# Turning the second product of the second feed-forward for twelve of sixteen expert passes

**Trace summary.** How to read it: one execution, slowest core, us unless ns; L and a number is a source line. 1 busy time by engine, 2 the same in 40 slices (tenths; PEclk the granted TensorE clock), 3 DMA queues, 4 the chain that set the end, 5 groups by cost and what they waited for, 6 DMA issues and landing times.

```text
span 289.6 us, 6333 instructions; the slowest of 8 cores (288.2 to 289.6 us)
## 1 busy us (share of the span) xinstructions
PE 268.9 (93%) x1987; PEld 207.3 (72%) x1987; DVE 205.6 (71%) x578; ACT 171.6 (59%) x424; POOL 78.4 (27%) x72
## 2 busy tenths in 40 slices
PE   7998796999999868799999699999999999999994
PEld 3742473445888656476887587787999899999994
DVE  0526686588688978999988786897565786555553
ACT  2566949799766664887758743668433433333430
POOL 2134036785556553531465220000000100000000
PEclk9999999799999999999999999999999999999999
DMA  6999300000000000000000000000000000000000
GB/s 153 295 320 346 118 2 0 0 2 2 1 2 0 2 2 0 1 2 2 2 1 1 2 0 3 0 2 1 2 2 0 3 32 5 2 3 0 1 2 36
DMA packets 2080, 9.81 MB, mean 34 GB/s; under 512 B 240, under 2 KB 384, under 8 KB 1536
## 3 DMA queue, kind: packets, MB, share of 16 engines
q1 hardware_dynamic: 2048, 9.41, 10.3%
HBM read 8.88 MB, written 0.52 MB: 32 GB/s over the span
## 4 chain that ended last, share of the span: by engine, by line
PE 74%; DVE 10%; ACT 5%; issue 5%; DMA 2%; POOL 1%; DVEq 0%; SPq 0%; ACTq 0%; POOLq 0%
PE ps L682 20%; PE ps L448 9%; PE ps L595 8%; PE ps L449 8%; PE ps L450 8%; PE ps L500 5%; PE ps L545 3%; PE ps L645 3%; PE ps L527 2%; DMA ctx_t<-ctxT 2%; DVE x L1004 2%; PE ps L634 2%; ACT kp L720 2%; PE ps L535 1%; PE ps L625 1%
## 5 line engine op out<-in xcount | busy, mean ns | idle before, releaser
L796 ACT ACTIVATE work<-ps 128x512 f32<-128x512 f32 x64 | 38.3, 601 | 61.2 <-PE ps L450 60.4
L682 PEld LDWEIGHTS ps<-w_sb,work 128*128 128x128 f32 x512 | 65.6, 191 | 7.5 <-issue 2.9
L682 PE MATMUL ps<-w_sb,work 128*128 128x128 f32 x512 | 67.1, 275 | 0.3 <-DVE x_in L1023 0.3
L1012 DVE SCALAR_TENSOR_TENSOR work<-work,ps 128x512 f32<-128x512 f32 x64 | 42.7, 681 | 21.3 <-ACT work L796 21.1
L1079 POOL TENSOR_TENSOR work<-work 128x512 f32<-128x512 f32 x32 | 40.9, 1278 | 37.1 <-ACT work L784 37.1
L1004 DVE SCALAR_TENSOR_TENSOR x<-ps,r,x 128x128 f32<-128x128 f32 x128 | 35.9, 343 | 5.5 <-PE ps L595 4.7
L595 PEld LDWEIGHTS ps<-w,work 128*128 128x128 f32 x256 | 32.0, 191 | 8.8 <-issue 7.6
L595 PE MATMUL ps<-w,work 128*128 128x128 f32 x256 | 35.3, 281 | 2.3 <-POOL work L1079 2.2
L781 ACT ACTIVATE work<-work 128x512 f32<-128x512 f32 x32 | 20.2, 632 | 23.4 <-DVE work L991 23.4
L1052 POOL TENSOR_TENSOR rs<-vv,minus_half 128x4 f32<-128x4 f32 (+1 forms) x8 | 9.7, 1216 | 87.6 <-DVE vv L867 87.0
L991 DVE TENSOR_SCALAR work<-ps,packed 128x512 f32<-128x512 f32 x32 | 23.8, 744 | 3.5 <-PE ps L450 3.4
(11 more groups left out here) (142 smaller groups left out, 461.0 us busy)
## 6 DMA issues: line engine op xcount, KB each, us to landing
work<-w SPq DMA_DIRECT2D x1, 2048.0 KB, 17.3
w_sb<-w SPq DMA_DIRECT2D x1, 2048.0 KB, 24.7
work<-w10T SPq DMA_DIRECT2D x1, 1024.0 KB, 10.6
w<-w20T SPq DMA_DIRECT2D x1, 1024.0 KB, 19.2
ex<-qk SPq DMA_DIRECT2D x1, 512.0 KB, 5.0
ctx_t<-ctxT SPq DMA_DIRECT2D x2, 256.0 KB, 8.4
x_in<-x SPq DMA_DIRECT2D x2, 256.0 KB, 9.0
pt<-vo SPq DMA_DIRECT2D x1, 512.0 KB, 7.9
```

The lines of the kernel that those rows point to most:

```text
L682: mm = pe.matmul(BANK[yb][:, P * s:P * s + P], s1[:, j % 4, P * s:P * s + P], w21_sb[:, j, :], start=(c == 0 and s == 0), stop=(c == C1 - ...
L796: act.activation(th1[:, j % 2, :], BANK[b], ACT.Tanh, scale=0.5).then_inc(th1_ready[t], 1)
L1012: dve.scalar_tensor_tensor(out=s1[:, j % 4, :], in0=th1[:, j % 2, :], scalar=1.0, in1=BANK[hb], op0=ALU.add, op1=ALU.mult).then_inc(free[h ...
```

**Starting point.**

| what | before |
|---|---|
| time, median of 3 runs | 291.08 us (290.94 to 292.4) |
| profiled execution, its own time | 291.21 us |
| its span on the slowest core | 289.6 us (all cores 288.2 to 289.6) |
| busy: TensorE, weight loads, VectorE, ScalarE, GpSimd | 268.9, 207.3, 205.6, 171.6, 78.4 us |
| mean granted TensorE clock, by core | 0.991 to 1.000 |
| y1 products (L682), x512 | 67.1 us busy, 275 ns each |
| Tanh of h1 (L796), x64 | 601 ns each |
| chain that ended last, TensorE's share | 74% |

**Reference program.**

```python
x = x + cross_attention_0(layernorm(x), ctx)          # 8 heads of 64
x = x + moe_0(layernorm(x))                           # 16 experts, top 4, width 128
x = x + cross_attention_1(layernorm(x), ctx, ctx)     # 16 heads of 8
# second feed-forward: 8 experts, top 2, width F = 512
weights = softmax(xn @ choice.T)
k_w, k_idx = top_k(weights, 2)
cw = sum(one_hot(k_idx, 8) * k_w[..., None], axis=-2)
for e in range(8):
    y = y + cw[:, e:e+1] * (silu(xn @ W1[e]) @ W2[e])
x = x + y
```

**Modification.** For experts 2 to 6 of tile 0 and 0 to 6 of tile 1 the second product is turned: the weight block is the stationary operand, and the 512 tokens of the activation move, in three float32r products. This needs the activation and the weights as high part and rest. ScalarE copies the high part of each chunk (hi1), GpSimd subtracts to get the rest (lo1; VectorE for one chunk of tile 1), and four steps (w21s) split the weights once. The output now has tokens along the columns, so the route weights are transposed (rT1), sent to DRAM and spread over all partitions by DMAs; VectorE multiplies and adds each expert's output into a transposed sum, and TensorE transposes that sum back once for each tile (aT). Five products that nobody reads are put in each of two more places of TensorE. Tile 1's output is stored in two halves. The residual stream is kept in one buffer for each tile (x_at), and the order table MERGE is new.

```diff
+TURNED = ((2, 7), (0, E1 - 1))
+LATE = 5
 UNREAD = (TILE, TILE, 2 * P)
 UNREAD_K0 = (2 * P, 2 * P)
 UNREAD_T3, UNREAD_H0, UNREAD_S1 = 4, 8, 5
+UNREAD_T2, UNREAD_K0_LATE = 5, 5
...
+def turned(j, t):
+    return TURNED[t][0] <= j // C1 < TURNED[t][1]
...
+def second_experts(t=0):
     steps = []
-    for j in range(E1 * C1 + 3):
+    for j in range(E1 * C1 + LATE):
         if j < E1 * C1:
             steps += [("h1", j)]
         if 0 <= j - 1 < E1 * C1:
             steps += [("s1", j - 1)]
-        if 0 <= j - 3 < E1 * C1:
-            steps += [("y1", j - 3)]
-            if (j - 3) % C1 == C1 - 1:
-                steps += [("acc1", (j - 3) // C1)]
-    return steps + [("store", 0)]
+            if turned(j - 1, t):
+                steps += [("hi1", j - 1)]
+        if 0 <= j - 2 < E1 * C1 and turned(j - 2, t):
+            steps += [("lo1", j - 2)]
+        for lag in (4, 3):
+            c = j - lag
+            if 0 <= c < E1 * C1 and lag == (4 if turned(c, t) else 3):
+                steps += [("y1", c)]
+                if t == 0 and c % C1 == C1 - 1:
+                    steps += [("acc1", c // C1)]
+        c = j - LATE
+        if t and c >= 0 and c % C1 == C1 - 1 and turned(c, t):
+            steps += [("acc1", c // C1)]
+        if t and j == E1 * C1 + 1:
+            steps += [("aT", 0)]
+    return steps + [("acc1", E1 - 1)] * t + [("aT", 0)] * (1 - t) + [("store", 0)]
...
+def lo_on_dve(j, t):
+    return t == 1 and j > 26
...
+        def wait_slot(eng, j, t, ring):
+            if nth(j, t) >= ring:
+                wait_y1_done(eng, j - ring, t)
+            elif nth(j, t) == ring - 1:
+                name, last, of_tile = ("h1", E1 * C1 - 1, 0) if t else ("h0", E0 - 1, 1)
+                wait_full(eng, banks_of(name, last, of_tile)[0], name, last, of_tile)
+            elif t:
+                wait_y1_done(eng, C1 * TURNED[0][1] - 1, 0)
+        def chunk_of(j, t):
+            return s1t[:, j % 6, :] if t else s1[:, j % 4, :]
+        def rest_of_s1(eng, j, t):
+            eng.wait_ge(hi_ready[t], nth(j, t) + 1)
+            wait_slot(eng, j, t, 2)
+            return eng.tensor_tensor(s1_lo[t][nth(j, t) % 2][:, :], chunk_of(j, t),
+                                     s1_hi[t][nth(j, t) % 3][:, :].bitcast(F32), ALU.subtract)
...
+                if name == "rT1":
+                    wait_emptied(sp, 0, name, j, t)
+                    sp.dma_start(r_rows[t:t + 1, :].rearrange("a (e n) -> (a e) n", n=TILE),
+                                 rT[t][0:E1, :]).then_inc(r_sent[t], 16)
+                    sp.wait_ge(r_sent[t], 16)
+                    if t:
+                        for i in range(E1 // 2):
+                            sp.dma_start(r_b[1][:, 2 * i:2 * i + 2, :].rearrange("p a n -> p (a n)"),
+                                         r_rows[1:2, 2 * TILE * i:2 * TILE * i + 2 * TILE].broadcast_to([P, 2 * TILE])
+                                         ).then_inc(r_spread[1][i], 16)
+                    else:
+                        spread(TURNED[0][0])
+                        spread(TURNED[0][0] + 1)
+                elif name == "acc1" and t == 0 and TURNED[0][0] <= j < TURNED[0][1] - 2:
+                    wait_emptied(sp, banks_of("y1", C1 * j + C1 - 1, t)[0], "y1", C1 * j + C1 - 1, t)
+                    spread(j + 2)
+                elif name == "store" and t == 0:
+                    wait_emptied(sp, banks_of("aT", 0)[0], "aT", 0, t)
+                    sp.dma_start(out[t], x_at[t][:, :, :]).then_inc(stored, 16)
+                elif name == "store":
+                    sp.wait_ge(half_done, 1)
+                    sp.dma_start(out[t][:, 0:2, :], x_at[t][:, 0:2, :]).then_inc(stored, 16)
                     wait_emptied(sp, banks_of("y1", E1 * C1 - 1, t)[0], "y1", E1 * C1 - 1, t)
-                    sp.dma_start(out[t], acc[t][:, :, :]).then_inc(stored, 16)
-            sp.wait_ge(stored, 16 * TILES)
+                    sp.dma_start(out[t][:, 2:4, :], x_at[t][:, 2:4, :]).then_inc(stored, 16)
...
+                    if (j, t) == (6, 1):
+                        unread_products(7, UNREAD_K0_LATE, A_hi, A_lo)
...
+                    elif (j, t) == (2, 0):
+                        unread_products(b, UNREAD_T2, A_hi, A_lo)
...
+                elif name == "aT":
+                    pe.wait_ge(acc_ready[t], TURNED[t][1] - TURNED[t][0] - 1)
+                    wait_free(pe, b, name, j, t)
+                    for n in range(SUBS):
+                        mm = pe.transpose(BANK[b][:, P * n:P * n + P], accT[t][:, P * n:P * n + P], ident[:, :])
+                    mm.then_inc(full[b], 1)
...
+                elif name == "y1" and turned(j, t):
+                    c = j % C1
+                    yb = banks_of(name, j - c + C1 - 1, t)[0]
+                    wait_lo(pe, j, t)
+                    if c == 0:
+                        wait_free(pe, yb, name, j + C1 - 1, t)
+                    pe.wait_ge(w21_split, j // W11 + 1)
+                    hi, lo = s1_hi[t][nth(j, t) % 3][:, :], s1_lo[t][nth(j, t) % 2][:, :]
+                    w_hi, w_lo = part_hi[j // W11][:, j % W11, :], part_lo[j // W11][:, j % W11, :]
+                    pe.matmul(BANK[yb], w_lo, hi, start=(c == 0), stop=False)
+                    pe.matmul(BANK[yb], w_hi, hi, start=False, stop=False)
+                    pe.matmul(BANK[yb], w_hi, lo, start=False,
+                              stop=(c == C1 - 1)).then_inc(full[yb] if c == C1 - 1 else y1_done[t], 1)
...
+                elif name == "hi1":
+                    wait_emptied(act, banks_of("h1", j, t)[0], "h1", j, t)
+                    wait_slot(act, j, t, 3)
+                    act.activation(s1_hi[t][nth(j, t) % 3][:, :], chunk_of(j, t), ACT.Copy).then_inc(hi_ready[t], 1)
+                elif name == "rT1":
+                    wait_full(act, b, name, j, t)
+                    act.activation(rT[t][0:E1, :], BANK[b][0:E1, :], ACT.Copy).then_inc(free[b], 1)
+                elif name == "w21s":
+                    if j == 0:
+                        act.wait_ge(prep_a, 5)
+                    last = (E0 // 2 - 1, E0 - 1, E0 - 1, E0 - 1)[j]
+                    wait_full(act, banks_of("h0", last)[0], "h0", last, t)
+                    act.activation(part_hi[j], w21_sb[:, W11 * j:W11 * j + W11, :], ACT.Copy).then_inc(w21_hi_done, 1)
...
+                elif name == "lo1" and lo_on_dve(j, t):
+                    rest_of_s1(dve, j, t).then_inc(lo_by_dve[t], 1)
...
+                elif name == "acc1" and turned(C1 * j, t):
+                    last = C1 * j + C1 - 1
+                    yb = banks_of("y1", last, t)[0]
+                    n = j - TURNED[t][0]
+                    wait_full(dve, yb, "y1", last, t)
+                    if t:
+                        dve.wait_ge(r_spread[t][j // 2], 16)
+                    else:
+                        dve.wait_ge(r_spread[t][j % 2], 16 * (n // 2 + 1))
+                    if n > 1:
+                        dve.wait_ge(acc_ready[t], n - 1)
+                    dve.tensor_tensor(added[t] if n else accT[t][:, :], BANK[yb], r_b[t][:, j if t else j % 2, :],
+                                      ALU.mult).then_inc(free[yb], 1)
+                    if n:
+                        if n == 1:
+                            wait_emptied(dve, banks_of("y1", last - C1, t)[0], "y1", last - C1, t)
+                        wait_emptied(dve, yb, "y1", last, t)
+                        dve.tensor_tensor(accT[t][:, :], accT[t][:, :], added[t], ALU.add).then_inc(acc_ready[t], 1)
+                elif name == "aT":
+                    if t == 0:
+                        wait_emptied(dve, banks_of("y1", E1 * C1 - 1, t)[0], "y1", E1 * C1 - 1, t)
+                    wait_full(dve, b, name, j, t)
+                    flat = x_at[t][:, :, :].rearrange("p s d -> p (s d)")
+                    dve.tensor_tensor(flat, BANK[b], flat, ALU.add).then_inc(free[b], 1)
...
+                        if t and s == 1:
+                            ins.then_inc(half_done, 1)
...
+                        wait_full(pool, banks_of("k0", H0 - 1)[0], "k0", H0 - 1, t)
+                    pool.wait_ge(w21_hi_done, j + 1)
+                    pool.tensor_tensor(part_lo[j], w21_sb[:, W11 * j:W11 * j + W11, :], part_hi[j].bitcast(F32),
+                                       ALU.subtract).then_inc(w21_split, 1)
+                elif name == "lo1" and not lo_on_dve(j, t):
+                    rest_of_s1(pool, j, t).then_inc(lo_by_pool[t], 1)
```

More of the change, by code:

```diff
@@ L177 @@
 STREAMS = ([of(t, attention(t)) for t in range(TILES)] + [of(t, first_experts()) for t in range(TILES)]
[L178 to L186, removed]
+           + [of(t, second_experts(t)) for t in range(TILES)] + [of(1, [("w21s", p) for p in range(SUBS)])])
+MERGE = ("000000000000000000000000000000000000001000100011101101100101110110011122222111111011222212121122"
+         "221112221211221222222222212222112222222212221222212222222211222201220202101031011301333333300333"
```

(124 more changed lines are left out.)

24 lines of the change are left out of this document (12 added, 12 removed).

**After the run.** Faster: a run takes 0.91% less time than it did.

| | before | changed |
|---|---|---|
| time, median | 292.14 us (20 runs) | 289.42 us (20 runs) |
| ratio | 1 | 0.9909, 95% interval 0.9889 to 0.993 |
| profiled execution, its own time | 291.21 us | 289.83 us |
| its span, by core | 288.2 to 289.6 us | 284.5 to 288.2 us |

The kernel became 2.7 us faster where 8 were forecast, and the cores, which ended within 1.4 us of each other, now differ by 3.7 us. One of the changed kernel's 20 runs, with one core at a lower granted clock, took 294.6 us; such runs are left out of the ratios and, in the experiments, of the medians and spans.

The account below looks back on a forecast made before the run. TensorE was taken as the bound where the change acts. Savings of 5.6 (tile 1), 2.7 (tile 0), 0.7 (holes) and 0.3 us (store), less about 1.2 us, gave net 8 us: 283.0 us, range 279.5 to 288.5.

Parts of the forecast that it names:

- A turned chunk takes 1.39 us in place of 1.60: Tile 1's second experts alone: six 512-column products 0.23 us apart make a chunk 1.39 us, saving 0.20 us each.
- the 5.6 us forecast: Saving forecast for tile 1's 28 turned chunks, out of at most 9.6 us for all forty-eight.
- The other engines must keep up: Per turned chunk of 1.39 us: GpSimd's subtraction about 1.28 us, ScalarE's Tanh and copy 1.23 us; both fit, barely.
- The spreading of the routes as a small sum: Transposes and spreading of the routes together were charged as a loss of about 1.2 us.
- a cost of 1.2 us: Forecast loss for transposes and spreading of the routes, set against the savings.
- Two thirds of 4 us for tile 0: Tile 0's 20 turned chunks, beside tile 1's second attention: 2.7 us credited, as ScalarE would have almost nothing free.
- The reason I had feared: Tile 0's stretch: ScalarE, already 13.6 of 20 us busy with attention, gets 5.7 us more from nine chunks.
- The filled holes, 0.7 us: Filling TensorE's holes, since the granted clock dipped once before the change, was to save 0.7 us.
- the store in halves, 0.3 us: Storing the output in halves was to save 0.3 us.
- The way to be slower that was named: GpSimd's 1.28 us and two handovers set chunks at 1.6 us or more, ScalarE delays attention: 293 us; slower: 0.09.

**Why the prediction was right in direction and wrong in size.**

The change was forecast to save 8 us (291.1 to 283.0 us); it saved 2.7 us, ratio 0.9909. The main cause is that the twenty turned chunks of tile 0, woven with tile 1's attention, gave nothing (that stretch took 68.4 us before and after), and that tile 1's part lost gain to two waits of VectorE: its stage was 4.8 us shorter without them, 3.3 us with one of them, and only 0.7 us on the slowest core, which had both.

**A turned chunk takes 1.39 us in place of 1.60.** Right. Six products 0.23 us apart were measured, 1.40 us for a chunk. With both waits of tile 1 taken out, its stage from first to last Tanh took 43.7 us against 48.5 us before, 4.8 of the 5.6 us forecast; as it stood it took 45.2 us on cores that the DMA wait did not hold up, and up to 47.8 us on the slowest.

**"The other engines must keep up."** This step failed. It held 1.39 us against GpSimd's subtraction and against ScalarE's two operations; both did fit, but VectorE was left out, and each engine was priced alone. Adding the transposed sum has two SBUF operands and took 1.80 us beside GpSimd's subtraction, 0.69 us without it. With the wait for the routes gone and the sum's operand moved to PSUM, tile 1's stage fell from 45.2 to 43.7 us and the span of the median core by 1.4 us. The median time fell by 1.1 us (288.5 to 287.4 us), but single cores came late in three runs, for a reason that stays open, and the times alone would not tell the gain.

**The spreading of the routes as a small sum.** It was part of a cost of 1.2 us; it turned out to be a wait. The four transfers of 512 KB took 8.2 us each in the median on the slowest core, and on five of eight cores VectorE waited 1.6 to 3.8 us for the first. Since the slowest core sets the time, a wait that differs by core costs its largest value: with rows that were already there all cores ended within 1.1 us and the slowest 2.1 us earlier. The median time fell by less, 0.7 to 1.0 us, and by the times alone that is not clear of noise.

**Two thirds of 4 us for tile 0.** This step failed too: nothing came, 68.4 us before and after on every core. The sum took tile 0's chunks for six adjacent products, and held back a third because ScalarE would be full. Busy time of that stretch on the slowest core, before and then changed (length; TensorE, weight loads, VectorE, ScalarE, GpSimd, with their instructions; granted clock, DMA share, GB/s):
```profile
165.60:233.99 68.39, 67.98 (x569) 57.71 (x568) 49.67 (x127) 34.30 (x83) 3.30 (x3) 1.00 0.01 2
163.98:232.39 68.41, 65.99 (x472) 50.25 (x471) 52.36 (x116) 49.72 (x107) 38.48 (x27) 1.00 0.10 21
```
TensorE's work shrank by 2.0 us, and its idle time grew by as much, from 0.4 to 2.4 us. So about half of the 4 us was never saved, and the rest was lost again in waits. A float32r product took 0.31 to 0.34 us to the start of its follower, not 0.23, wherever it came right behind a float32 one, and 0.32 us ahead of the attention's products on 64x64 and 128x64 blocks. With attention between the chunks 29 such places were left of 32, where the forecast counted on twenty fewer; an estimate for the 17 that stayed, at 0.09 us each, is 1.5 us:
```profile
202.13 0.48 PE L813 MATMUL ps<-s_hi,A 128*128 128x512 f32 x1
202.45 0.39 PE L814 MATMUL ps<-s_hi,w_hi 128*128 128x512 f32 x1
202.68 0.40 PE L815 MATMUL ps<-op_lo,w_hi 128*128 128x512 f32 x1
203.00 1.11 PE L764 MATMUL ps<-vp,pt 128*64 128x16 f32 x32
```
Here the second product starts 0.32 us after the first, and the float32 products of the attention 0.32 us after the third. And TensorE, which hardly waited in that stretch before, now waited six times for activations, 1.9 us in all (before once, 0.2 us), because VectorE, in order, was first busy with tile 1's attention or, as here, with its normalization:
```profile
223.03 0.40 PE L815 MATMUL ps<-op_lo,w_lo 128*128 128x512 f32 x1
223.63 0.47 PE L563 MATMUL ps<-in_lo,w_hi 128*128 128x512 f32 x1 [0.20 <-DVE work L1186]
...
224.86 0.40 PE L815 MATMUL ps<-s_lo,w_lo 128*128 128x512 f32 x1
225.95 0.47 PE L563 MATMUL ps<-in_lo,w_hi 128*128 128x512 f32 x1 [0.70 <-DVE work L1186]
```
The new transposes of tile 0's routes are in TensorE's work with 0.6 us. That the stretch gave nothing is measured; why is read from the trace, not shown by a run. The reason I had feared, ScalarE filled by the copies, is excluded as the main one: without tile 0's copies and subtractions the stretch was 68.1 us. Two runs that undid tile 0 alone took 73.8 to 75.3 us for it, but each added stalls of its own. In the one with the order of before, taking out its one stall of 3.9 us and the low clock behind it leaves an estimate of 68.3 to 68.4 us, which again says that these chunks gave nothing; no run without a stall shows it.

**The filled holes, 0.7 us, and the store in halves, 0.3 us.** Products that nobody reads were put into two places of TensorE so that its granted clock would not fall. Right in size. Before, the clock stood at 0.50, the lower of its two levels, for 3.4 us on seven of eight cores (on the slowest from 52.0 us, after 4 us in which TensorE was busy for 2.4); after, on none. Tile 0's first Tanh came 1.0 us earlier in the mean of the cores (164.8 to 163.8 us); how much of it is the holes and how much the new order was not tried. The one core that kept its clock before got there at 164.1 us, the other seven at 164.9 us in the mean, which suggests that most of it is the clock. From VectorE's last operation to the end there are 2.1 us in place of 2.4. But one more turned product and the transposes of the sum now come behind the last Tanh, and the end after it grew from 7.1 to 8.0 us.

The way to be slower that was named, GpSimd's subtraction and its handovers setting the chunk, did not happen: undisturbed, GpSimd started every 1.40 us. A close relative did, GpSimd and VectorE holding each other up.

**What to carry to other kernels.**

Price new work on every engine, and in pairs: two operations that each fit may exclude each other. A saving for each step that was read from a stretch with nothing else in it holds only there; where other work is woven in, count the neighbours again. And when data now arrive by DMA on all cores, ask for the worst core's arrival.

**What the runs showed of the hardware.**

- A VectorE tensor_tensor on two SBUF operands and a GpSimd one run by turns: 128x512 took 1.80 in place of 0.69 us, and when VectorE came first GpSimd's took 1.80 in place of 1.30 us. Even 32 elements for each partition took 1.82 us in place of 0.19 beside a subtraction of 1024. With one operand in PSUM neither slowed (0.69 and 1.31 us).
- A float32r product of 512 columns starts its follower 0.23 us later, but 0.31 to 0.34 us right behind a float32 product. Ahead of one it stays at 0.23 us, except ahead of the attention's products on 64x64 and 128x64 blocks, where it took 0.32 us.
- When TensorE stood from 174.8 to 178.7 us, its granted clock fell to 0.50 at 178.1 us and stayed there until 184.9 us; float32r products then started 0.43 us and more apart.
